# A gated delta rule stage: bfloat16 products that nobody reads, behind the products of the triangular inverse

**Profile.** One profiled execution on the slowest core, in us unless ns is written; L12 is line 12 of the kernel. 1 busy time (PEld: TensorE's weight loads), 2 busy tenths in 40 slices (PEclk: granted clock), 3 DMA queues, 4 the chain that ended last, 5 costly groups with the idle time before them and its releaser, 6 DMA issues. The chain is left out here.

```text
span 4135.8 us, 87675 instructions
## 1 busy us (share of the span) xinstructions
PE 3354.9 (81%) x35932; PEld 2420.2 (59%) x35932; DVE 2178.6 (53%) x4773; ACT 1441.3 (35%) x3393; POOL 821.8 (20%) x860
## 2 busy tenths in 40 slices
PE   3588888888888888888677779165569999999998
PEld 3366666666666666767666657164535555455554
DVE  5456666655676566666344445343533444454444
ACT  1444444434444443443133322031123333323431
POOL 0000010300001310002256632354200011001110
PEclk6788987888897888887598989587778999999989
DMA  4200000300001200001175442255520000000000
GB/s 140 94 17 18 23 8 17 98 12 23 18 13 38 78 17 18 17 8 45 61 256 184 140 135 92 81 189 196 188 81 12 21 21 26 26 11 21 16 16 16
DMA packets 188090, 257.74 MB, mean 62 GB/s; under 512 B 31664, under 2 KB 135728, under 8 KB 187312
## 3 DMA queue, kind: packets, MB, share of 16 engines
q1 hardware_dynamic: 152240, 180.67, 13.6%
q0 software_dynamic: 18432, 50.49, 3.4%
q10 hardware_dynamic: 17024, 20.97, 1.4%
HBM read 171.08 MB, written 81.00 MB: 61 GB/s over the span
## 5 line engine op out<-in xcount | busy, mean ns | idle before, releaser
L522 PE MATMUL banks<-s_d_xT,s_w_qkvg 128*128 128x512 f32 x640 | 350.5, 675 | 31.2 <-DMA s_d_xT<-xnT 17.8
L2434 ACT ACTIVATE s_g_pT<-banks 128x1536 f32<-128x1536 f32 (+1 forms) x96 | 153.0, 1594 | 448.2 <-PE banks L2322 448.2
L615 DVE SCALAR_TENSOR_TENSOR s_d_kq<-banks,s_conv_w,s_d_kq 128x511 f32<-128x511 f32 (+2 forms) x384 | 285.8, 745 | 42.6 <-ACT s_d_kq L567 32.6
L2398 DVE TENSOR_REDUCE s_g_nmax<-banks 128x4 f32<-128x512 f32 (+3 forms) x128 | 188.0, 1490 | 191.8 <-PE banks L2306 191.5
L1634 PE MATMUL banks<-s_q_xsT,s_q_w 128*128 x1008 | 174.5, 300 | 96.6 <-POOL s_q_w L1587 56.8
L1634 PEld LDWEIGHTS banks<-s_q_xsT,s_q_w 128*128 128x128 f32 x1008 | 160.9, 208 | 136.3 <-issue 124.2
L2747 PE MATMUL banks<-s_m_we,s_m_tT 128*128 128x512 f32 x512 | 233.9, 602 | 3.5 <-DVE s_m_x L2810 3.2
L593 ACT ACTIVATE s_d_square<-banks 128x128 f32<-128x128 f32 x512 | 134.7, 277 | 201.0 <-PE banks L551 200.9
L522 PEld LDWEIGHTS banks<-s_d_xT,s_w_qkvg 128*128 128x128 f32 x640 | 123.1, 211 | 134.1 <-issue 108.8
L567 ACT ACTIVATE s_d_kq<-banks,s_conv_w 128x512 f32<-128x512 f32 x128 | 87.9, 687 | 314.1 <-PE banks L522 313.9
L1687 DVE SCALAR_TENSOR_TENSOR s_q_hm<-s_q_lrow,s_q_w,s_q_hT 128x128 f32<-128x128 f32 x252 | 94.6, 376 | 188.6 <-ACT s_q_hT L1666 166.3
(11 more groups left out here) (376 smaller groups left out, 7835.3 us busy)
## 6 DMA issues: line engine op xcount, KB each, us to landing
s_q_w<-w12p SPq DMA_DIRECT2D x128, 257.0 KB, 5.3
s_q_xs<-xs SPq DMA_DIRECT2D x32, 516.0 KB, 4.3
s_r_xT<-xfT SPq DMA_DIRECT2D x12, 1024.0 KB, 6.6
s_r_work<-xf SPq DMA_DIRECT2D x24, 512.0 KB, 4.1
og<-s_d_o SPq DMA_DIRECT2D x16, 512.0 KB, 2.9
s_b_og<-og SPq DMA_DIRECT2D x8, 1024.0 KB, 9.0
s_x_in<-x SPq DMA_DIRECT2D x8, 512.0 KB, 4.8
xf<-s_xf_rows SPq DMA_DIRECT2D x8, 512.0 KB, 3.7
```

The lines of the kernel that those rows point to most:

```text
L522: ins = e.matmul(bk[6 + j % 2][:], w[:, par, c, self.COL[what] + h * P:self.COL[what] + (h + 1) * P], xT[:, c, :], start=(c == 0), stop=(c ...
L615: e.scalar_tensor_tensor(d[:, a:], bk[6 + j % 2][:, 0:SEQ - a], cw[:, par, k0 + 3 - a:k0 + 4 - a], d[:, a:], ALU.mult, ALU.add).then_inc(s ...
L2398: e.tensor_reduce(self.nmax[:, t, :].rearrange("p (k d) -> p k d", k=4)[:, :, 16], psum[:, 0:4, a:a + (t + 1) * P], AX.X, ALU.max, negate= ...
L2434: e.activation(self.pT[c][:], psum[:, 0:4, 0:self.COLUMNS[c]], ACT.Exp).then_inc(self.exped, 1)
```

**Starting point.**

| what | value |
|---|---|
| time, median of 3 | 4127.62 us (4114.86 to 4130.69) |
| profiled execution: its time, its span | 4137.53 us, 4135.8 us |
| mean granted TensorE clock of the profiled execution | 0.852 of full speed |
| TensorE matmuls busy, whole span | 3354.9 us (81%) |
| VectorE busy, whole span | 2178.6 us (53%) |
| ScalarE busy, whole span | 1441.3 us (35%) |

**Reference program.**

```python
def step(state, inp):
    q_t, k_t, v_t, a_t, b_t = inp
    retained = jnp.einsum('bhvk,bhk->bhv', state, k_t)
    a4 = a_t[..., None, None]
    b4 = b_t[..., None, None]
    rk = retained[..., None] * k_t[:, :, None, :]
    vk = v_t[..., None] * k_t[:, :, None, :]
    state = a4 * (state - b4 * rk) + b4 * vk
    o_t = jnp.einsum('bhvk,bhk->bhv', state, q_t)
    return (state, o_t)
...
state0 = jnp.zeros((bsz, H, VD, KD), jnp.float32)
_, outT = jax.lax.scan(step, state0, (qT, kT, vT, aT, bT))
```

**Change tried.** A method `idle_tensor` issues one matmul: a 128x128 bfloat16 identity times the 128x128 bfloat16 mask `negm` repeated 4 times, 512 columns, into PSUM bank 3. It waits for nothing, signals nothing, and nobody reads what it writes. It is issued on TensorE behind each of the 5 products T and 5 products Z of the levels, and once behind the last transposes, 11 times in an inversion and 352 times in the program. Each time it stands after the first of two `yield`s, so a piece of the other work may stand between the product and it.

```diff
             ins.then_inc(self.T_made, 1)
             yield
+            self.idle_tensor(e)
             yield
             e.wait_ge(self.B_made, 7 * m + l)
             e.wait_ge(self.XT_made, 5 * m + l)
@@
                     ins = e.matmul(bk[2][r, 32 * a:32 * a + 32], XT[r, a, :], TB[r, a, :], start=True, stop=True)
             ins.then_inc(self.Z_made, 1)
             yield
+            self.idle_tensor(e)
             yield
@@
                 ins = e.transpose(bk[1 + c][:, h * P:(h + 1) * P], X[:, c, h, :], g.ident[:])
             ins.then_inc(self.X_turned, 1)
         yield
+        self.idle_tensor(e)
         yield
@@
+    def idle_tensor(self, e):
+
+        e.matmul(self.g.bank[3][:].rearrange("p (h n) -> p h n", h=H), self.g.identb[:], self.g.negm[:, None, :].broadcast_to((P, H, P)), start=True, stop=True)
```

**Estimate beforehand.** It took the stage as bound by TensorE's work and the chain product, copy, product. Added cost of 46 us less 68 us from a higher clock gave about 22 us less than 4127.6: 4106 us, range 4025 to 4185 us.

**Effect.** The kernel now needs 1.2% less time.

| | time, median | ratio to the kernel before |
|---|---|---|
| before | 4129.15 us (4114.86 to 4131.9, 4 runs) | |
| with the change | 4081.16 us (4069.61 to 4098.82, 4 runs) | 0.9875, 95% interval 0.9846 to 0.9904 |

The change saves 1.25%, some 50 us. The profiled execution took 4087.99 us, its span is 4086.3 us, and its mean granted clock is 0.889 where before showed 0.852. This pair makes the rise look larger than it is: over all executions on record the clock of the whole program lay between 0.847 and 0.870 before (51 executions, mean 0.857) and between 0.874 and 0.889 with the change (4 executions, mean 0.881). The two ranges do not meet.

A forecast was written before the change was run, and what follows sets the result against it.

The forecast's parts named there:

- TensorE bounds the stage where the change acts: In the stage with the inversions, TensorE was taken as the busiest engine: 1540 of 1811 us, against VectorE's 1143.
- If the clock rises from 0.83 to about 0.875, TensorE's 1540 us shrink by about 5%, of which some 68 us reach the end: In the stage with the inversions, added dense work shortens idle time a little, so a higher clock saves some 68 us.
- faster by over 0.5%: Whole program: chance 0.47, beside 0.22 for within 0.5% and 0.31 for slower by over 0.5%.
- Four tenths of 77 us are absorbed in pauses, 46 us stay: On TensorE in the stage: 77 us added at full clock, four tenths absorbed in front of pauses, 46 us left.
- The sum is 22 us saved: Whole program: 46 us of added cost less 68 us of clock gain, about 22 us less than 4127.6.
- A product of 0.22 us doesn't fill a pause of 2.83 us: At TensorE's pauses in the stage: each added product shortens idle time a little, but cannot fill a 2.83 us pause.
- 352 equal products: On TensorE in the stage: each added product delays the next instruction 0.22 us, 77 us in all at full clock.

**Why the prediction was right.**

The main cause of the outcome: the added products raise TensorE's clock in a stage that ran about a third of its time at 1.2 GHz, and that brings more than their time costs. In the profiled executions the mean granted clock of the stage went from 0.83 to 0.88 and the stage from 1856.3 to 1813.6 us; the program went from 4129.15 to 4081.16 us, 0.9875 of before (0.9846 to 0.9904). Over all executions the program's clock was 0.847 to 0.870 before and 0.874 to 0.889 with the change.

- "TensorE bounds the stage where the change acts": right. It was busy for 1576 of 1856 us, and its clock moved the time of the stage.
- "If the clock rises from 0.83 to about 0.875, TensorE's 1540 us shrink by about 5%, of which some 68 us reach the end": right in kind and close in size. Apart from the added products, which take at least 77 us, TensorE's work in the stage took at least 77 us less, and 5% of 1540 is 77. But the 0.875 was put as an "if", with no row behind it: that the stage reached 0.88 was in part luck, and the chance given to "faster by over 0.5%" was only 0.47. That the clock is the means is shown by two kernels with 352 products in the same places: with 16 columns instead of 512 the time was 4153.32 us (1.0040), and with 512 columns in a 32x32 corner of the array 4201.5 us (1.0173), at stage clocks of 0.81 and 0.83. What sets the change apart from them is only the columns or the rest of the array.
- "Four tenths of 77 us are absorbed in pauses, 46 us stay": close, and a guess too. In the kernel with the corner products, whose clock did not rise, TensorE's busy time grew by 102 us and its idle time fell by 50, so about half was absorbed. If the same share holds for the change, some 38 us stay, which is an estimate; 70 us, the loss with the corner products, is the upper bound.
- "The sum is 22 us saved": the sign was right and the size less than half of the measured saving of some 50 us, of which 43 us lie in the stage. The miss is in the idle time. In the prediction's terms, busy time was to stay the same (77 added, 77 saved), as it did, and idle time was to fall by 22 us: 31 absorbed, less 9 of the clock's gain that were not to reach the end. It fell by 43 us. Both guesses erred to the same side: more of the added time was absorbed, and, by the estimate above, nearly all that the clock gave back reached the end.
- "A product of 0.22 us doesn't fill a pause of 2.83 us": right, and the long pauses stayed (2.50 and 2.94 us in the profile after). But it was not needed. A product need not keep the clock from falling; it can also bring it back sooner: with the one product behind the transposes, 32 in all, the program took 4099.77 us (0.9928). In the row of pieces there before the change TensorE was busy almost without a gap from 1107.8 to 1116.7 us at 1.2 GHz; with the product there, the piece behind it took 1.44 us, partly at the low clock, and the next ones ran at full speed.
- What the prediction did not see is that the places are far from alike. It priced 352 equal products. Run by themselves, the 160 behind T gave 1.0027 of the time before (a loss), the 160 behind Z 0.9957, the 32 behind the transposes 0.9928. The last product of each inversion took 264 ns on average before, 243 ns with the transposes' product alone and 259 ns with the 320 others: a product helps what runs soon behind it. The net result of a place is also a matter of price: the 320 others raised the stage clock more (0.87, against 0.84 with the 32 alone) and still gave only 0.9979, since ten times as many products have to be paid for.

The Trainium skill, page "TensorE: Matmul & The Clock Gate", Part 1, ties TensorE's clock to how busy the engine has been recently, and gives an idle state at 1.2 GHz and a busy one at 2.4 GHz. The trace agrees on the two levels: windows inside a stretch show 1.00 or 0.50, and one across a change something between. It does not bear out that being busy is enough, by the 9 us at 1.2 GHz above and by the 352 corner products of 512 columns each, which left the clock at 0.83. The measurement decides: in these places the clock followed how much of the array the products used, and over how many columns, and not the time for which TensorE was occupied.

Open remains what the three sets do together: the product of the ratios of the part behind the transposes and of the rest is 0.9907, the change has 0.9875, with overlapping uncertainties. No run tells whether the corner products failed for their 32 rows or their 32 columns, or whether a dense product in f32 would do the same as one in bfloat16. It was not settled either whether the products do worse one `yield` later (4112.01 us, 0.9916, 0.9886 to 0.9947).

**What to carry to other kernels.**

Where TensorE bounds a stage and its granted clock is well under 1.00, look in the timeline for stretches where pieces take twice their usual time although nothing waits, and put one dense product (the whole array, 512 columns) into such a stretch, or several into a pause that another engine ends anyway: 96 products in such pauses gave 0.9925 and together with the change 0.9800. Try each place alone, since each added product costs up to its full slot, 0.22 us here at full clock: one kind of place lost time, and 32 products of 352 carried more than half of the gain. Judge by the time, not by the clock: with two products per place the stage clock rose from 0.88 to 0.92, and the saving was 0.95% instead of 1.25%, with intervals that overlap.

**What the runs showed of the hardware.**

- TensorE can be busy nearly without a gap for 9 us and stay at 1.2 GHz, on f32 products of 64 columns and of 64x64 and on f32 transposes. It came back to full speed within the eight f32 products of 256 columns that followed. These windows of the kernel before (columns as in the stage's rows) show it:

```profile
1108.00:1110.00 2.00, 2.00 (x18) 1.88 (x18) 0.57 (x1) 0.27 (x1) 0.00 (x0) 0.50 0.00 0
1110.00:1112.00 2.00, 2.00 (x12) 2.00 (x10) 0.30 (x1) 0.92 (x2) 0.00 (x0) 0.50 0.00 0
1112.00:1114.00 2.00, 2.00 (x11) 2.00 (x11) 0.95 (x5) 1.43 (x2) 0.00 (x0) 0.50 0.00 0
1114.00:1116.00 2.00, 2.00 (x16) 1.88 (x16) 0.00 (x0) 0.07 (x1) 1.79 (x1) 0.50 0.00 0
```

- A product of 512 columns in one 32x32 corner of the array did nothing for the clock (0.83), the same with all 128 rows and columns raised it to 0.88.
- Products in a corner of the array are not cheaper than full ones: the next product started 0.31 us after one of 512 columns in a 32x32 corner and 0.22 us after one over the whole array. 352 of them cost the program some 70 us, about 0.20 us each. Even products of 16 columns cost 0.05 us each.
- Of the time added to TensorE where its clock did not change (102 us), half came out of its idle time (50 us).
